# One filter step of 64 tiled products in place of two of 32, and block 1's x turned on TensorE

### What is the reference?

```python
h = _layernorm(x, axis=-1) * (1 + ca) + sa
q = silu(causal_dwconv(h @ Wq, conv_q))      # 4 taps a channel, 1024 channels
k = silu(causal_dwconv(h @ Wk, conv_k))
v = silu(causal_dwconv(h @ Wv, conv_v))
beta = sigmoid(h @ Wb)
o, S = delta_rule_chunkwise(l2norm(q), l2norm(k), v, beta)   # A = kb k^T, T = inv(I + tril(A, -1)), ...
o = w_global * o + (1 - w_global) * (p0 * v + p1 * short3(v) + p2 * long31(v))
x = x + ga * (rmsnorm(o) @ Wo)
x = x + gb * tanh(((layernorm2(x) @ w) @ w1) @ w2 + bias)
```

### What does the change do?

Three things change. `conv64` takes four PSUM banks and makes all 64 products of a filter and block in one step, waiting for all four copies of the projection; `silu` waits for that one step. Block 1 is turned by TensorE with 16 more transposes into two banks and two copies to `h`, and its two DMA transposes go; loads of x wait accordingly. The order of all engines' lists and the banks named in them were made anew around this, also where nothing else changes.

```diff
-CONV_STEPS = {"k": 2, "q": 2, "v": 2}
+CONV_STEPS = {"k": 1, "q": 1, "v": 1}
...
-            def xt(q4, bank):
+            def xt(b, q4, bank):
+
                 pe.wait_ge(s_consts, 80)
-                pe.wait_ge(s_xn, 2)
-                bk = ps.take(pe, ("xt", q4), bank).bitcast(BF16)
+                pe.wait_ge(s_xn, 2 * b + 2)
+                bk = ps.take(pe, ("xt", b, q4), bank).bitcast(BF16)
                 for g in range(4 * q4, 4 * q4 + 4):
                     for i in range(2):
                         mm = e.transpose(bk[:, 256 * (g % 4) + 128 * i:256 * (g % 4) + 128 * (i + 1)],
...
-            def conv64(k, b, P, *banks):
-
-                pe.wait_ge(*ps.read("proj", k, b, 2 * P))
-                pe.wait_ge(*ps.read("proj", k, b, 2 * P + 1))
+            def conv64(k, b, *banks):
+
+                for p in range(4):
+                    pe.wait_ge(*ps.read("proj", k, b, p))
                 pe.wait_ge(s_cdiag, 2 * NO[k] + 2)
                 pe.wait_ge(s_zh[k], b + 1)
-                bks = [ps.take(pe, ("conv", k, b, 2 * P + r), banks[r]) for r in range(2)]
-                for i in range(2):
-                    for j in range(4):
-                        for r in range(2):
-                            for c in range(2):
-                                m = 4 * P + 2 * i + c
-                                o = 32 * NO[k] + 4 * m + j
-                                mm = e.matmul(bks[r][64 * c:64 * c + 64, 256 * i:256 * (i + 1)],
-                                              cdiag[64 * r:64 * r + 64, 64 * o:64 * o + 64],
-                                              zv[k][64 * r:64 * r + 64, m, 1 + j:257 + j], start=(j == 0), stop=(j == 3))
+                bks = [ps.take(pe, ("conv", k, b, p), banks[p]) for p in range(4)]
+                for P in range(2):
+                    for i in range(2):
+                        for j in range(4):
+                            for r in range(2):
+                                for c in range(2):
+                                    m = 4 * P + 2 * i + c
+                                    o = 32 * NO[k] + 4 * m + j
+                                    mm = e.matmul(bks[2 * P + r][64 * c:64 * c + 64, 256 * i:256 * (i + 1)],
+                                                  cdiag[64 * r:64 * r + 64, 64 * o:64 * o + 64],
+                                                  zv[k][64 * r:64 * r + 64, m, 1 + j:257 + j], start=(j == 0), stop=(j == 3))
                 mm.then_inc(s_conv[k], 1)
...
-            def xte(q4):
-
-                q.wait_ge(s_xt, q4 + 1)
-                q.wait_ge(*last_cast(0))
-                q.copy(hb[0][:, 1024 * q4:1024 * (q4 + 1)], ps.view("xt", q4).bitcast(BF16)).then_inc(ps.free("xt", q4), 1)
+            def xte(b, q4):
+
+                q.wait_ge(s_xt, 2 * b + q4 + 1)
+                q.wait_ge(*last_cast(b))
+                q.copy(hb[b][:, 1024 * q4:1024 * (q4 + 1)], ps.view("xt", b, q4).bitcast(BF16)).then_inc(ps.free("xt", b, q4), 1)
...
             def silu(k, b, p):
-                a.wait_ge(s_conv[k], 2 * b + p // 2 + 1)
+                a.wait_ge(s_conv[k], b + 1)
...
             def xld(n):
-                if n in (2, 3):
-                    d.wait_ge(s_xt, 2)
-                elif n >= 4:
+                if 2 <= n < 6:
+                    d.wait_ge(s_xt, 2 * (n // 2))
+                elif n >= 6:
                     turned(d, n // 2 - 1)
...
             def hturn(b, i):
                 d.wait_ge(s_xn, 2 * b + i + 1)
-                if b == 1:
-                    d.wait_ge(*last_cast(1))
-                else:
-                    for k in KINDS:
-                        d.wait_ge(s_proj[k], 4 * (b - 1))
-                    d.wait_ge(s_gmm, b - 1)
+                for k in KINDS:
+                    d.wait_ge(s_proj[k], 4 * (b - 1))
+                d.wait_ge(s_gmm, b - 1)
```

More of the change, by code:

```diff
@@ new lines, in _ @@
+            xt(1, 0, 7); xt(1, 1, 0); gmm(0, 6); proj("k", 0, 0, 0, 2); proj("k", 0, 0, 1); proj("k", 0, 0, 2)
+            proj("k", 0, 0, 3); gmm(1, 1); proj("k", 0, 1, 0, 4); proj("k", 0, 1, 1); proj("k", 0, 1, 2)
+            proj("k", 0, 1, 3); proj("k", 0, 2, 0, 3); proj("k", 0, 2, 1); proj("k", 0, 2, 2); proj("k", 0, 2, 3)
+            proj("k", 0, 3, 0, 5); proj("k", 0, 3, 1); proj("k", 0, 3, 2); proj("k", 0, 3, 3)
+            conv64("k", 0, 7, 0, 6, 2); proj("q", 0, 0, 0, 1); proj("k", 1, 0, 0, 4); proj("q", 0, 0, 1)
@@ new lines, in _ @@
+            proj("q", 0, 2, 3); proj("k", 1, 3, 2); proj("q", 0, 3, 0, 4); proj("k", 1, 3, 3); proj("q", 0, 3, 1)
+            lv(0, 0, 7); kkt(1, 5); proj("q", 0, 3, 2); conv64("k", 1, 2, 0, 6, 1); proj("q", 0, 3, 3); lv(0, 1, 3)
+            proj("v", 0, 0, 0, 7); proj("v", 0, 0, 1); proj("v", 0, 0, 2); lv(1, 0, 5); conv64("q", 0, 1, 4, 0, 3)
+            proj("v", 0, 0, 3); proj("v", 0, 1, 0, 6); proj("q", 1, 0, 0, 2); lv(0, 2, 5); lv(1, 1, 4)
+            proj("q", 1, 0, 1); proj("v", 0, 1, 1); proj("q", 1, 0, 2); proj("v", 0, 1, 2); attm(0, 7)
@@ new lines, in _ @@
+            proj("v", 0, 1, 3); proj("q", 1, 0, 3); lv(1, 2, 3); proj("v", 0, 2, 0, 5); proj("q", 1, 1, 0, 1)
+            proj("v", 0, 2, 1); sqmm("q", 0, 0, 4); lv(0, 3, 0); proj("v", 0, 2, 2); proj("q", 1, 1, 1)
+            proj("v", 0, 2, 3); proj("q", 1, 1, 2); proj("v", 0, 3, 0, 7); lv(1, 3, 6); sqmm("q", 0, 1, 3)
+            proj("v", 0, 3, 1); proj("q", 1, 1, 3); lv(0, 4, 2); proj("v", 0, 3, 2); sqmm("k", 1, 0, 4)
+            proj("q", 1, 2, 0, 0); proj("v", 0, 3, 3); proj("q", 1, 2, 1); fir(0, 0, 5); sqmm("k", 1, 1, 6)
@@ new lines, in _ @@
+            proj("k", 2, 3, 0, 1); fin(1, 4); proj("k", 2, 3, 1); vtr(1, 3, 6); proj("v", 2, 0, 0, 5)
+            proj("k", 2, 3, 2); proj("v", 2, 0, 1); spec(1, "a", 0, 3); lv(2, 3, 0); proj("v", 2, 0, 2)
+            spec(1, "a", 1, 7); proj("k", 2, 3, 3); spec(1, "c", 0, 4); proj("v", 2, 0, 3); proj("v", 2, 1, 0, 2)
+            spec(1, "c", 1, 0); proj("q", 2, 1, 0, 3); proj("v", 2, 1, 1); proj("q", 2, 1, 1); kkt(3, 1)
+            proj("v", 2, 1, 2); y(1, 0, 4); lv(2, 4, 5); proj("q", 2, 1, 2); y(1, 1, 7); proj("q", 2, 1, 3)
@@ new lines, in _ @@
+            lv(3, 1, 6); ks(2, 1, 5); proj("v", 2, 3, 3); vtr(2, 3, 7); n2(2, 0); proj("q", 2, 3, 0, 1)
+            proj("k", 3, 0, 0, 6); spec(2, "a", 0, 4); m1(2, 5); proj("q", 2, 3, 1); lv(3, 2, 2); spec(2, "a", 1, 0)
+            proj("q", 2, 3, 2); spec(2, "c", 0, 5); proj("k", 3, 0, 1); proj("q", 2, 3, 3); m2(2, 4)
+            spec(2, "c", 1, 2); proj("k", 3, 0, 2); proj("k", 3, 0, 3); proj("k", 3, 1, 0, 5); fin(2, 1)
+            proj("k", 3, 1, 1); conv64("v", 2, 0, 2, 4, 3); y(2, 0, 6); lg(2, 0, 7); y(2, 1, 1); lg(2, 1, 0)
@@ new lines, in _ @@
+            sqmm("q", 2, 1, 5); proj("q", 3, 1, 3); y(3, 1, 0); vtr(4, 2, 4); proj("q", 3, 2, 0, 2); qs(3, 3, 1)
+            proj("q", 3, 2, 1); lv(4, 1, 5); om(3); vtr(4, 3, 0); proj("v", 3, 2, 1); proj("q", 3, 2, 2); su(3, 0, 7)
+            attm(4, 4); proj("q", 3, 2, 3); proj("v", 3, 2, 2); spec(4, "a", 0, 5); lv(4, 2, 3); proj("v", 3, 2, 3)
+            spec(4, "a", 1, 1); su(3, 1, 7); su(3, 2, 2); spec(4, "c", 0, 6); proj("q", 3, 3, 0, 3)
+            proj("q", 3, 3, 1); spec(4, "c", 1, 6); proj("q", 3, 3, 2); lv(5, 0, 5); proj("q", 3, 3, 3)
@@ new lines, in _ @@
+            proj("v", 3, 3, 0, 1); su(3, 3, 6); proj("v", 3, 3, 1); proj("v", 3, 3, 2); lv(5, 1, 5)
+            proj("v", 3, 3, 3); conv64("k", 3, 3, 7, 4, 2); ks(4, 0, 5); lv(4, 3, 6); ks(4, 1, 1); lg(4, 0, 7)
+            lv(5, 2, 5); vtr(5, 0, 6); conv64("q", 3, 3, 5, 1, 2); vtr(5, 1, 7); sqmm("k", 3, 0, 4); lv(4, 4, 0)
+            lv(5, 3, 6); conv64("v", 3, 1, 2, 3, 7); sqmm("k", 3, 1, 0); proj("k", 4, 0, 0, 5); proj("k", 4, 0, 1)
+            proj("k", 4, 0, 2); sqmm("q", 3, 0, 6); lg(4, 1, 7); proj("k", 4, 0, 3); proj("k", 4, 1, 0, 1)
@@ new lines, in _ @@
+            lv(5, 4, 0); n1(4, 3); proj("k", 4, 1, 1); n2(4, 2); proj("v", 4, 0, 0, 7); proj("k", 4, 1, 2)
+            proj("v", 4, 0, 1); proj("k", 4, 1, 3); m1(4, 4); proj("k", 4, 2, 0, 5); m2(4, 0); vtr(5, 2, 6)
+            proj("k", 4, 2, 1); vtr(5, 3, 3); n1(5, 2); mcol(4, 1); fin(4, 4); spec(5, "a", 0, 0); proj("k", 4, 2, 2)
+            spec(5, "a", 1, 6); proj("v", 4, 0, 2); proj("k", 4, 2, 3); proj("v", 4, 0, 3); kkt(6, 4); n2(5, 2)
+            y(4, 0, 5); proj("k", 4, 3, 0, 7); y(4, 1, 0); proj("k", 4, 3, 1); m1(5, 2); proj("k", 4, 3, 2)
@@ new lines, in _ @@
+            qs(4, 4, 5); su(4, 0, 0); proj("k", 4, 3, 3); om(4); m2(5, 3); attm(5, 2); spec(5, "c", 0, 6); su(4, 1, 7)
+            sqmm("q", 3, 1, 0); spec(5, "c", 1, 3); su(4, 2, 6); fin(5, 5); mcol(5, 3); kkt(7, 2)
+            proj("v", 4, 1, 0, 4); su(4, 3, 5); proj("v", 4, 1, 1); proj("q", 4, 0, 0, 7); proj("v", 4, 1, 2)
+            proj("q", 4, 0, 1); proj("v", 4, 1, 3); proj("q", 4, 0, 2); lg(5, 0, 2); proj("q", 4, 0, 3)
+            proj("v", 4, 2, 0, 6); vtr(6, 0, 4); lg(5, 1, 1); lv(7, 0, 0); ks(5, 0, 5); vtr(6, 1, 7)
@@ new lines, in _ @@
```

(72 more changed lines are left out.)

717 lines of the change are left out of this document (299 added, 418 removed).

### Where does the old version spend its time?

One profiled execution on the slowest core, in us unless ns is written; L12 is line 12 of the kernel. 1 busy time (PEld: TensorE's weight loads), 2 busy tenths in 40 slices (PEclk: granted clock), 3 DMA queues, 4 the chain that ended last, 5 costly groups with the idle time before them and its releaser, 6 DMA issues.

```text
span 669.0 us, 20377 instructions; the slowest of 8 cores (654.7 to 669.0 us)
## 1 busy us (share of the span) xinstructions
PE 612.3 (92%) x6762; PEld 435.5 (65%) x6762; DVE 553.3 (83%) x1549; ACT 408.5 (61%) x901; POOL 100.5 (15%) x89
## 2 busy tenths in 40 slices
PE   2796978999898999799899999999998999999996
PEld 0342546888677888588788888878864555655442
DVE  2578375968689899679799998999996999999875
ACT  0165334767595789677676886687783465476412
POOL 0000000032014134141212121021012110011100
PEclk9988988999898999999999999999998999999999
DMA  8999999767980576954583754304029848646963
GB/s 224 318 312 299 289 269 289 267 87 86 122 144 17 97 136 80 111 132 55 80 160 41 105 77 70 50 19 159 13 44 219 156 99 201 174 111 202 185 181 141
DMA packets 113339, 97.38 MB, mean 146 GB/s; under 512 B 68931, under 2 KB 94163, under 8 KB 113110
## 3 DMA queue, kind: packets, MB, share of 16 engines
q1 hardware_dynamic: 89990, 81.37, 49.4%
q0 software_dynamic: 20944, 10.53, 13.6%
q10 hardware_dynamic: 2304, 4.20, 1.9%
HBM read 75.65 MB, written 14.69 MB: 135 GB/s over the span
## 4 chain that ended last, share of the span: by engine, by line
PE 68%; DMA 15%; DVE 6%; SPq 4%; issue 4%; ACT 2%; POOL 0%; DVEq 0%; ACTq 0%; POOLq 0%
PE ps L589 19%; PE ps L810 8%; PE ps L800 8%; PE ps L608 6%; PE ps L525 2%; DVE cdiag L1154 2%; SPq L2116 2%; PE ps L731 2%; DMA z_k<-w 2%; DMA h<-w1t 2%; DMA mst<-wmod 2%; PE ps L780 2%; PE ps L772 2%; PE ps L708 2%; PE ps L759 2%
## 5 line engine op out<-in xcount | busy, mean ns | idle before, releaser
L589 PE MATMUL ps<-h,wk_sb 128*128 128x256 bf16 x512 | 76.9, 281 | 4.1 <-DVE h L1275 3.1
L589 PE MATMUL ps<-h,wq_sb 128*128 128x256 bf16 x512 | 76.9, 275 | 1.9 <-DVE wq_sb L1011 1.9
L589 PE MATMUL ps<-h,wv_sb 128*128 128x256 bf16 x512 | 77.2, 276 | 0.0
L800 PE MATMUL ps<-wk_sb,ofm 128*128 128x512 bf16 x256 | 62.0, 386 | 2.2 <-DMA ofm<-o_d 2.2
L810 PE MATMUL ps<-wf_sb,wq_sb 128*128 128x512 bf16 x256 | 60.5, 379 | 0.0
L589 PEld LDWEIGHTS ps<-h,wk_sb 128*128 128x128 bf16 x512 | 48.6, 100 | 14.8 <-issue 6.9
L589 PEld LDWEIGHTS ps<-h,wq_sb 128*128 128x128 bf16 x512 | 48.3, 99 | 11.7 <-issue 3.4
L589 PEld LDWEIGHTS ps<-h,wv_sb 128*128 128x128 bf16 x512 | 47.6, 99 | 7.6 <-issue 1.0
L1386 DVE TENSOR_TENSOR E<-NN,cb_sb 128x512 bf16<-128x512 bf16 x112 | 49.7, 449 | 2.1 <-PE ps L660 1.0
L800 PEld LDWEIGHTS ps<-wk_sb,ofm 128*128 128x128 bf16 x256 | 24.8, 99 | 29.2 <-issue 4.6
L810 PEld LDWEIGHTS ps<-wf_sb,wq_sb 128*128 128x128 bf16 x256 | 24.7, 98 | 27.0 <-issue 0.2
(11 more groups left out here) (259 smaller groups left out, 1613.4 us busy)
## 6 DMA issues: line engine op xcount, KB each, us to landing
xs<-x SPq DMA_DIRECT2D x16, 512.0 KB, 7.7
mst<-wmod POOLq DMA_DIRECT2D x16, 512.0 KB, 6.9
xf<-x SPq DMA_DIRECT2D x16, 512.0 KB, 4.7
out<-xf SPq DMA_DIRECT2D x16, 512.0 KB, 3.2
o_d<-ob ACTq DMA_DIRECT2D x16, 256.0 KB, 4.3
kst<-w SPq DMA_DIRECT2D x6, 512.0 KB, 11.4
kst<-wmod SPq DMA_DIRECT2D x5, 512.0 KB, 9.8
w1t_sb<-wk SPq DMA_DIRECT2D x4, 512.0 KB, 13.8
```

The lines of the kernel that those rows point to most:

```text
L589: mm = e.matmul(bk[:, 256 * i:256 * (i + 1)], wsb[k][:, 2048 * p + 256 * g + 128 * i:2048 * p + 256 * g + 128 * (i + 1)], hb[b % 2][:, 256 ...
L800: mm = e.matmul(bk, ofm[n % NOF][:, 128 * g:128 * (g + 1)], wk_sb[:, 1024 * g + 512 * half:1024 * g + 512 * half + 512], start=(g == 0), s ...
```

### How long did it take before?

| | before |
|---|---|
| time, median of 3 | 666.75 us |
| the profiled execution's own time | 670.67 us |
| its span on the slowest core (core 1) | 669.0 us |
| spans of the 8 cores | 654.7 to 669.0 us |
| granted TensorE clock, by core | 0.971 to 0.984 |
| TensorE busy | 612.3 us (92%) |
| VectorE busy | 553.3 us (83%) |
| ScalarE busy | 408.5 us (61%) |
| TensorE busy, 0 to 90 us | 66.0 of 90 us |
| TensorE busy, 90 to 110 us | 12.8 of 20 us |
| TensorE busy, 300 to 500 us | 197.5 of 200 us |
| VectorE busy, 300 to 500 us | 184.6 of 200 us |
| DMA, 60 to 135 us | 20.45 MB, mean 273 GB/s |

### Faster or slower?

Change in run time: +1.5%.

The changed kernel takes 677.86 us (median of 4 runs, 676.92 to 678.27), beside 667.54 us for the kernel before on the same chip (4 runs, 665.54 to 670.37). The ratio is 1.0149, with a 95% interval of 1.0109 to 1.0190: about 10 us slower, where 660.5 us was forecast.

The account below looks back on a forecast made before the run. Loads were taken to bound the kernel up to about 108 us, then TensorE to 500 us with VectorE close behind. The terms -4.5 + 0.5 - 5.5 + 3.3 = -6.2 us took 666.75 to 660.5 us, range 651 to 669 us.

Parts of the forecast that it names:

- The start: the two transposes of block 1 leave the load queue, 4.5 us.: Load-bound stretch up to about 108 us: of 9.5 us in two DMA transposes, about half, 4.5 us, comes back.
- The 0.5 us for the extra transposes: At the start: 16 transposes on TensorE and two copies fall where TensorE idles, costing the end 0.5 us.
- 24 fewer switches into and out of tiled products, 5.5 us.: Filters: 24 of 48 switches into and out of 64x64 tiles go, 0.23 us each, 5.5 us of TensorE time.
- I give back 3.3 us for waits on banks and on the later silus: Filters: VectorE fills 92% and four banks are left for all else, so 3.3 us of savings are lost.
- The strongest other way: 0.6 us of starved TensorE at each of 24 steps, 672 us.: Filters: waits for four copies and banks, later silus cost 14.4 us, ending about 672 us; slower by over 0.5%: 0.15.
- TensorE is the bound from 108 to 500 us, with VectorE close behind.: From about 108 to 500 us: TensorE bounds, busy 98 and 99 of 100 us, VectorE at 92.

### Why was the prediction wrong?

The prediction was 660.5 us, faster; the kernel took 677.86 beside 667.54 us, 1.5% slower.

**The main cause** of the 10 us is that the re-made order lays GpSimd's four long multiplications (128x2048 elements, 4.1 us each, scaling the output matrix) against VectorE instructions that read two operands from SBUF, and VectorE stands until GpSimd's instruction is over: at 226.8 us a product of 128x512 took 4.34 us, whose median is 0.42. Added up over all VectorE instructions far over their median, the time so held is 6.3 us a core before and 12.3 us after. In the new order TensorE has nothing else to do then: it waits 3.35 us at 200 us, 2.2 us at 230 us and 3.41 us at 277 us, and behind all three its clock falls to the 1.2 GHz level for a while (0.64 granted from 204 to 207 us, 0.52 from 234 to 237 us, 0.55 from 282 to 285 us). It was shown by cutting each multiplication into eight and touching nothing else: the changed kernel went from 1.0149 to 0.9990 of before, 10.6 us less, while the kernel before gained 3.8 us by the same cut. The difference of 6.8 us (+-4 us by the intervals) is the part of the outcome that is the order's laying them worse; the other 3.8 us were there to be had before.

The Trainium skill, "SBUF — State Buffer", section "Who interferes with whom", states it as a lock: a VectorE instruction with two SBUF inputs contends with a GpSimd instruction that reads SBUF, and the later one is blocked for the whole of the other. The traces agree: with one piece of 4.09 us on GpSimd VectorE's 0.42 us became 4.34, with pieces of about 0.7 us it became 0.89, and a statistics instruction of one input that began on another core 0.16 us behind such a multiplication (197.26 and 197.10 us) took its usual 0.68 us.

**The second cause** is the grain of the merged step. Making each merged step as two halves with their own waits, banks and signals, in the same places, gave 1.0066 of the kernel before, 5.6 us (+-3.5) less than the changed kernel; and with the short multiplications in as well, 0.9921 beside 0.9990. In the order of before the same merging cost 4.15%, of which halves gave back 3.0%. The medians put the multiplications first; by the intervals it can't be said which of the two is the larger.

Point by point:

- *The start: the two transposes of block 1 leave the load queue, 4.5 us.* As a gain of this step alone that missed: turning block 1 on TensorE in the old order, with nothing else of the change, gave 1.0019 of the kernel before, nothing. The loads of Wq behind the transposes did go out some 8 us earlier, but those of Wv ended when they did before. In the changed kernel, with its new order, TensorE is busy 3.8 us longer from 60 to 110 us, and 2.6 us of that are lost by 160 us. What is left at the end of the span wasn't isolated. The 0.5 us for the extra transposes isn't contradicted: no cost of them was seen.
- *24 fewer switches into and out of tiled products, 5.5 us.* Right as TensorE's time: its products for the filters take 46.9 us in place of 53.3, 6.4 us less (0.27 us each). It was bought with waits, and as time of the kernel it wasn't seen (next point). The kernel with half steps back to back has 47.9 us (16.3 + 15.9 + 15.7), most of the same saving. So it comes from the halves standing back to back, and needs no merged wait.
- *"I give back 3.3 us for waits on banks and on the later silus": this is the step that failed.* The sum had 9.5 us of savings after the turning's cost and ended 10.3 us to the other side, so 19.8 us went in place of 3.3. Two parts of it are measured: 6.8 us (+-4) from the multiplications, a price of the new order, which the sum put at nothing, and 5.6 us (+-3.5) from the merged step's grain. The other 7 to 8 us are forecast savings that don't reach the end: with half steps and short multiplications the changed kernel is 1.5 us (+-4) faster than the kernel before with short multiplications, where 9.5 us were forecast. What takes them isn't settled. One candidate is VectorE's wait of 3.82 us for a turned x at 405 us; moving it gave 2.4 us in the medians, inconclusive. Another, seen in traces alone and partly gone with half steps, is the issue of the first store of the output on ScalarE's queue, 3.79 us in place of 0.38, behind which TensorE waited 3.1 us. Of the reasons that the step named, the later silus are in the 5.6 us; and all merged steps together waited 2.6 us for ScalarE and VectorE instructions that free a bank, none over 1.1 us.
- *The strongest other way: 0.6 us of starved TensorE at each of 24 steps, 672 us.* The direction was right, and the form wrong: the loss isn't spread over the steps. On the slowest core's trace it is five waits of 2.2 to 3.4 us, each behind one late instruction, with 1.5 to 1.7 us of clock lost behind each of the three gaps of over 3 us that were looked at (at 186, 200 and 277 us).
- *TensorE is the bound from 108 to 500 us, with VectorE close behind.* That was read from 300 to 500 us, where TensorE was idle for 2.5 of 200 us, and where the changed kernel is idle for 4.1. Most of the loss lies from 110 to 300 us, where TensorE was idle for 9.6 of 190 us in the mean of the cores before, and is for 19.4 after. The forecast read nothing of that stretch but one filter step, and it holds all four long GpSimd instructions.

The change also made the order of all engines' lists anew. The forecast priced only the pieces of work that changed. In a kernel of fixed lists the order is part of the change, and here it weighed at least as much as the pieces.

### What carries over to other kernels?

Where GpSimd runs beside a busy VectorE, count its longest instruction that reads SBUF as a possible hold of that length for every two-operand SBUF instruction of VectorE, and cut it into pieces: here eight pieces took 34% longer on GpSimd and made both kernels faster. When a change comes with a new order of the lists, compare the stretches that still have idle time, not those that are full. To save switches between tile shapes, put the halves of a step side by side, but keep each half's own waits and signal.

### What did the runs show of the hardware that wasn't expected?

- A VectorE instruction with two SBUF operands was held for a whole GpSimd instruction: 4.34 us for 0.42 at 226.8 us, 4.26 for 0.42 at 276.4 us, 3.91 for 0.22 at 197.2 us. Instructions with one operand in PSUM beside the same multiplication, at 257 to 261 us, took their usual 0.48 and 0.68 us.
- Eight GpSimd multiplications of 128x256 took 5.47 us beside VectorE's work, one of 128x2048 took 4.09 us.
- Gaps of TensorE of 3.1 to 3.4 us, and one of 2.2 us, were each followed by the clock's lower level; behind the three longer ones that were worked out it cost 1.5 to 1.7 us: behind the first the granted clock was 0.52 for 3 us and 0.91 for the next 3.
- One DMA issue on ScalarE's queue took 3.79 us where others took 0.34 to 0.38, with two loads of 512 KB issued 3 to 4 us ahead on SyncE's queue and one on GpSimd's. What held it wasn't tested.
